# Adding two bias rows in PSUM with a matmul of ones instead of on VectorE

### What is the reference?

```python
for i in range(L):                                   # L = 4 layers
    xn = layer_norm(x, ln1_w[i], ln1_b[i])
    x = x + mha(xn, mask, in_proj_w[i], in_proj_b[i], out_proj_w[i], out_proj_b[i])
    #   mha ends in:  out @ Wo.T + bo                  <- bias bo
    xn = layer_norm(x, ln2_w[i], ln2_b[i])
    h = gelu(xn @ ffn1_w[i].T + ffn1_b[i])           # 128 -> 512
    x = x + (h @ ffn2_w[i].T + ffn2_b[i])            # 512 -> 128, <- bias b2
return layer_norm(x, final_w, final_b)
```

### Which lines change?

Before, each encoder job had two bias additions on VectorE. After, a matmul of four column groups writes the bias to `bankR` first, and the products accumulate on it. Its stationary operand is ones on 96 partitions; its moving operand holds the bias split into three bfloat16 parts, on partitions 0, 32 and 64, with zeros on the others. VectorE makes the parts of both biases once in each layer, at position 13 of its first job. The rotary jobs lose a small copy.

```diff
+                def bias_product(k):
+                    mm4(bankR[:], ones_b[0:96, :], bias_parts[0:96, k, :].unsqueeze(1).broadcast_to([96, TT, D]), stop=False)
+
                 def out_project(b, j):
                     pe.wait_ge(attnT_ready, b + j + 1)
-                    if not rope_job and j % 4 == 0:
-                        pe.wait_ge(fpack_loaded, 4 * (b + j) + 16)
+                    if not rope_job:
+                        if j % 4 == 0:
+                            pe.wait_ge(fpack_loaded, 4 * (b + j) + 16)
+                        if j % JOBS == 0:
+                            pe.wait_ge(bias_ready, (b + j) // JOBS + 1)
+                        bias_product(1)
...
-                        last = mm4(bankR[:, t * D:(t + 1) * D], attnT[:, t * P:(t + 1) * P], wo)
+                        last = mm4(bankR[:, t * D:(t + 1) * D], attnT[:, t * P:(t + 1) * P], wo, start=rope_job,
+                                   stop=(rope_job or t == TT - 1))
...
+                    if t == 0:
+                        bias_product(0)
                     for ft in range(FT):
                         last = mm4(bankR[:, t * D:(t + 1) * D], fhT[:, ft, t * P:(t + 1) * P],
                                    fp_sb[:, FP_W2 + ft * D:FP_W2 + (ft + 1) * D],
-                                   start=(ft == 0), stop=(ft == FT - 1))
+                                   start=False, stop=(t == TT - 1 and ft == FT - 1))
...
-                    v.tensor_tensor(rows, rows, o, ALU.add).then_inc(x_added, 1)
-                    dve.wait_ge(x_added, 2 * (b + j) + 1)
-                    if rope_job:
-                        v.tensor_copy(spare[:, 0:1], half[:, 0:1]).then_inc(x_added, 1)
-                    else:
-                        bo = fp_sb[:, FP_BO:FP_BO + D].unsqueeze(1).broadcast_to([P, TT, D])
-                        v.tensor_tensor(rows, rows, bo, ALU.add).then_inc(x_added, 1)
+                    v.tensor_tensor(rows, rows, o, ALU.add).then_inc(x_added, 2)
+
+                def split_biases(b, j):
+
+                    if j % JOBS == 0:
+                        dve.wait_ge(fpack_loaded, 4 * (b + j) + 16)
+                        ch = Chain(dve, bias_step, (b + j) // JOBS, 4)
+                        raw = fp_sb[0:96, FP_B2:FP_BO + D].rearrange("p (a c) -> p a c", c=D)[:, 0:3:2, :]
+                        rows = rows_of_parts[0:96]
+                        ch.link(v.tensor_scalar(bias_parts[0:96], raw, rows, None, ALU.mult))
+                        ch.link(v.scalar_tensor_tensor(out=raw, in0=raw, scalar=rows, in1=bias_parts[0:96],
+                                                       op0=ALU.mult, op1=ALU.subtract))
+                        v.tensor_copy(bias_parts[32:64], raw[32:64])
+                        ch.link(v.tensor_copy(bias_parts[64:96], raw[64:96]))
+                        ch.link(v.tensor_tensor(raw[64:96], raw[64:96], bias_parts[64:96], ALU.subtract))
+                        v.tensor_copy(bias_parts[64:96], raw[64:96]).then_inc(bias_ready, 1)
+                        ch.end()
...
-                    v.tensor_tensor(rows, rows, y, ALU.add).then_inc(f_added, 1)
-                    dve.wait_ge(f_added, 2 * (b + j) + 1)
-                    b2 = fp_sb[:, FP_B2:FP_B2 + D].unsqueeze(1).broadcast_to([P, TT, D])
-                    v.tensor_tensor(rows, rows, b2, ALU.add).then_inc(f_added, 1)
+                    v.tensor_tensor(rows, rows, y, ALU.add).then_inc(f_added, 2)
...
+            v.tensor_reduce(rows_of_parts, ident[:, 0:65:32], axis=AX.X, op=ALU.add)
```

More of the change, by code:

```diff
@@ L153, in hybrid_kernel @@
         spare = sb("spare", [P, 4])
+        bias_parts = sb("bias_parts", [P, 2, D], BF16)
+        rows_of_parts = spare[0:P, 2:3]
         OT = sb("OT", [P, QUADS, T])
@@ L257, in hybrid_kernel @@
         x_added = sem("x_added")
+        bias_step = sem("bias_step")
+        bias_ready = sem("bias_ready")
         h_ready = sem("h_ready")
@@ L1320, in attention @@
                 if not rope_job:
-                    extras += [(ffn_lns, -1, (19, 1)), (ffn_lna, -1, (21, 1)), (ffn_add, -1, (39, 1))]
+                    extras += [(split_biases, -1, (13, 1)), (ffn_lns, -1, (19, 1)), (ffn_lna, -1, (21, 1)), (ffn_add, -1, (39, 1))]
                     extras += [(lambda b, j, n=n: first_ln(b, j, n), 2, (17 + 8 * n, 1)) for n in range(2)]
```

### What did one profiled run look like?

The page is one execution under the profiler, slowest core; times in us unless marked ns, Lnnn a source line. Parts: engine busy times, 40 slices in busy tenths (PEclk is TensorE's granted clock), DMA queues, the critical chain, the costliest instruction groups (busy, mean ns, idle before and its releaser), DMA issues.

```text
span 2646.2 us, 106828 instructions
## 1 busy us (share of the span) xinstructions
PE 2269.0 (86%) x46638; PEld 1421.7 (54%) x46638; DVE 1765.9 (67%) x5525; ACT 1467.9 (55%) x2646; POOL 910.9 (34%) x1037
## 2 busy tenths in 40 slices
PE   3689899898998999989989988896898777888993
PEld 1345455555554555555555555586664444445993
DVE  6877777777777777777778886332467777773212
ACT  0356766766667666676666655543334444455451
POOL 6333334333333333333424343322322333222226
PEclk9789999999999999999999999998999888889997
DMA  4253333334233333342322220356743222113784
GB/s 116 80 153 103 117 107 96 111 110 126 88 114 112 104 113 97 110 126 89 100 77 63 72 85 24 120 164 180 198 124 86 68 66 63 59 30 120 224 232 141
DMA packets 162546, 289.02 MB, mean 109 GB/s; under 512 B 28504, under 2 KB 116312, under 8 KB 160344
## 3 DMA queue, kind: packets, MB, share of 16 engines
q1 hardware_dynamic: 153696, 264.23, 33.1%
q0 software_dynamic: 8384, 17.97, 2.5%
HBM read 227.33 MB, written 95.96 MB: 122 GB/s over the span
## 4 chain that ended last, share of the span: by engine, by line
PE 54%; DVE 20%; ACT 11%; POOL 6%; issue 4%; DMA 3%; SPq 1%; POOLq 0%; ACTq 0%; DVEq 0%
PE bank L461 21%; PE bank L570 8%; PE bank L614 8%; DVE mx L1236 6%; PE bank L760 4%; PE bank L750 4%; ACT big L841 4%; PE bank L634 3%; ACT fhT L872 2%; POOL big L1534 1%; ACT L841 1%; ACT L872 1%; PE bank L468 1%; DVE stats L923 1%; POOL fp_sb L1511 1%
## 5 line engine op out<-in xcount | busy, mean ns | idle before, releaser
L841 ACT ACTIVATE big<-bank 128x512 f32<-128x512 f32 x1600 | 925.9, 599 | 746.1 <-PE bank L461 736.6
L1236 DVE TENSOR_REDUCE mx<-bank 128x16 f32<-128x512 f32 (+1 forms) x1440 | 903.8, 655 | 380.2 <-PE bank L578 376.7
L461 PE MATMUL bank<-QS,KS 99*32 99x512 bf16 (+3 forms) x10240 | 639.0, 308 | 40.6 <-ACT big L841 33.9
L570 PE MATMUL bank<-KS,QS 96*32 96x512 bf16 (+15 forms) x10240 | 575.0, 290 | 94.2 <-DVE mx L1236 57.9
L1534 POOL TENSOR_SCALAR_AFFINE_SELECT big<-big 128x768 f32<-128x768 f32 (+1 forms) x416 | 264.3, 659 | 696.7 <-ACT big L841 696.7
L614 PE MATMUL bank<-big,V 128*9 128x512 f32 (+3 forms) x5120 | 430.5, 443 | 8.8 <-POOL big L1534 6.8
L570 PEld LDWEIGHTS bank<-KS,QS 96*32 96x32 bf16 x10240 | 238.0, 98 | 369.0 <-DVE mx L1236 153.5
L461 PEld LDWEIGHTS bank<-QS,KS 99*32 99x32 bf16 x10240 | 216.3, 99 | 202.0 <-ACT big L841 94.3
L578 PE MATMUL bank<-mask_a,ident_b 128*32 128x64 bf16 (+1 forms) x5760 | 298.5, 195 | 0.0
L909 ACT ACTIVATE big<-bank,big 128x256 f32<-128x256 f32 x368 | 151.2, 471 | 220.9 <-PE bank L750 220.8
L614 PEld LDWEIGHTS bank<-big,V 128*9 128x9 f32 x5120 | 126.7, 92 | 145.0 <-issue 79.1
(11 more groups left out here) (216 smaller groups left out, 2902.8 us busy)
## 6 DMA issues: line engine op xcount, KB each, us to landing
big<-e_pack SPq DMA_DIRECT2D x92, 578.0 KB, 4.8
QS<-part_scr SPq DMA_DIRECT2D x480, 96.0 KB
KS<-part_scr SPq DMA_DIRECT2D x480, 96.0 KB
part_scr<-parts SPq DMA_DIRECT2D x80, 384.0 KB
x_rows<-in_alibi SPq DMA_DIRECT2D x47, 384.0 KB, 5.2
y_rows<-in_alibi SPq DMA_DIRECT2D x47, 384.0 KB, 5.9
big<-x_rows SPq DMA_DIRECT2D x92, 128.0 KB, 2.6
y_rows<-big SPq DMA_DIRECT2D x92, 128.0 KB
```

Of the source, the lines that this page charges most:

```text
L461: last = mm(out[c:c + 32], stationary[:, c:c + 32], moving, start=start, stop=stop)
L570: mm(bk[h * SUB:(h + 1) * SUB, col:col + w], Q[0:ROW_MAX, 4 * quad + h, i * SUB:(i + 1) * SUB], K[0:ROW_MAX, 4 * quad + h, 0:w], start=(co ...
L841: A(dst, src, ACT.Exp).then_inc(exp_done, 1)
L1236: v.tensor_reduce(mx[:, quad, k, 0:w], src, axis=AX.X, op=ALU.max).then_inc(a_used, 1)
```

### What were the times without the change?

| | |
|---|---|
| time, median of 3 runs | 2644.23 us (2634.21 to 2648.63) |
| profiled execution | 2648.05 us, span 2646.2 us |
| PE busy | 2269.0 us, 86% of the span |
| PEld (weight loads) busy | 1421.7 us, 54% |
| DVE busy | 1765.9 us, 67% |
| ACT busy | 1467.9 us, 55% |
| POOL busy | 910.9 us, 34% |
| chain that ended last | PE 54%, DVE 20%, ACT 11% |

### What was expected?

The prediction took TensorE to bound most of an encoder job, with VectorE on the chain after the output projection. From 2644 us, 8 saved in 32 jobs and 4 added by the splits gave 2640 us, between 2627 and 2654.

### Did it help?

About level: a run takes 0.25% more time than it did.

The change takes 2650.73 us (median of 42 runs, 2643.71 to 2660.23) against 2645.43 us before (42 runs, 2634.21 to 2653.0). The ratio is 1.0025, with a 95% interval of 1.0017 to 1.0032: some 6.6 us slower by the ratio, small but clear.

The account below looks back on a forecast made before the run.

Parts of the forecast that it names:

- main chance: Whole kernel: a time within 0.5% of the kernel before, given a chance of 0.70.
- the 4 forecast: Start of each layer: splitting the biases four times on VectorE adds 4 us to the kernel.
- the 8 forecast: All 32 encoder jobs: bias products in place of VectorE additions take 8 us off the kernel.
- I estimate 1 us each on the chain: Bias split, six small VectorE operations four times: 1 us each time, some of the work absorbed.
- a net gain of 0.26 us: Each encoder job: 0.44 us added by bias products, 0.70 us saved from the output addition.
- The price of the products: TensorE, both bias products: 0.22 us of the chain each, 0.44 us a job.
- The output addition: VectorE behind the output projection: on the chain with 0.70 us, all of it saved within 1.07 us of PE idle.
- The feed-forward addition: VectorE behind the feed-forward product: off the chain, so removing its 0.69 us only lengthens VectorE's wait for TensorE.
- The rival named in the forecast: Behind the output projection: GpSimd or ScalarE ends the same waits, nothing gained, 2662 us; slower had chance 0.10.

### Why was the prediction wrong?

The forecast was 2640 us, no difference worth the name and if anything a little faster, in a range of 2627 to 2654. The time, 2650.73 us, lies in that range, and 0.25% is inside the 0.5% to which the forecast gave its main chance, but the kernel became slower, clear of the noise. That the number came so near is in part luck: the split cost some 14 us more than the 4 forecast, and the other terms gained more than the 8 forecast, so the two errors partly cancelled.

**The main cause of the outcome.** The biases are split into bfloat16 parts by VectorE at the start of each of the four layers, ahead of the last normalisation of the attention. That keeps VectorE for 3.38 us, TensorE stops for 2.84 us, and it then runs at 1.2 instead of 2.4 GHz, for about 3.5 us in layers 1 and 3 and about 7 in layers 0 and 2. The first job of a layer takes 51.8 us or more instead of 47.3. With the split in the first layer only and everything else of the change in place, the kernel took 2634.91 us, ratio to before 0.9961; with the split alone added to the kernel before, it took 2663.05 us, ratio 1.0081. The loss is the split's, and the rest of the change is a gain.

**The step that failed: "I estimate 1 us each on the chain" for the split.** It measured 4.5 us in a layer of the change, 51.82 us for the first job against 47.32 for a plain one. Three parts of the step were off.

- *The size of the work.* I took half of the columns to mean half of the 0.69 us of an addition over 512, at most 2.1 us for six operations. The two operations on 96x256 took 0.87 and 0.96 us, and the four on 32 partitions 0.28 to 0.42 each: six operations in series come to 3.38 us with their gaps.
- *Where it stands.* I called the stretch crowded and still took some of the work to be absorbed. An engine runs its list in order, so what counts is the next result that TensorE needs: the normalisation, two operations behind the split. With the split one position later, behind that normalisation, the same six operations cost 1.44 us in a layer instead of 4.5, and the kernel took 2636.99 us, ratio 0.9975 (0.9961 to 0.999). They also ran faster there, 2.52 us in all, which explains at most 0.86 of the 3.1 us.
- *The clock.* The forecast had no term for it. In layer 1, after the 2.84 us of idle time, the granted clock was 0.50 for some 3.5 us with TensorE busy all along, and it fell at this wait in each of the four layers; with the split one position later, where TensorE waited 0.94 us, it stayed at 1.00. The Trainium skill, in "TensorE: Matmul & The Clock Gate", section "What's actually happening", says that the gate sets the clock by how busy TensorE has lately been and knows only these two levels; the trace agrees. One job shows the wait without the drop: with the feed-forward bias back on VectorE, TensorE waited the same 2.84 us in layer 2, the clock stayed at 1.00, and that first job took 50.41 us, 2.90 over a plain one of 47.51. In layers 1 and 3 of the same kernel, where the clock fell behind the wait, the first jobs took 4.2 and 4.0 us over a plain one. By this one job the wait costs 2.9 us, and some 1.6 of the 4.5 us of layers 1 and 3 of the change are the clock's (1.1 to 1.3 in that other kernel); in layer 2 of the change, with the longer stretch of low clock, it is 2.5 of 5.4. In layer 0 the clock explains nothing: the kernel before lost it there too, from 168 to 178.5 us, and the change for as long in two stretches.

**The gain in a plain job: the sum was too small, and one of its reasons was false.** Forecast were 0.44 us for two bias products and 0.70 us from one addition, a net gain of 0.26 us. Measured was 0.45 us, 47.77 to 47.32.

- The price of the products was right: each takes 0.22 us of TensorE's time.
- The output addition was taken as 0.70 us, all of it on the chain. With it alone back on VectorE, a plain job took 47.59 us, so it was worth 0.49. Once TensorE no longer waits 0.67 us for the score bank, it waits 0.17 us for ScalarE: shortening the last link of a wait gained no more here than the distance to the next.
- The feed-forward addition was called off the chain, because VectorE idles soon behind it. With it alone back on VectorE a plain job took 47.50 us, so it was worth 0.40. It reached TensorE by a way that its own engine's idle time does not show: GpSimd's two masking operations took 1.63 us while this addition ran and 1.22 without it, and TensorE waited 0.3 us for them. Both came back with this addition alone, and neither with the output addition alone. This accounts for 0.3 of the 0.4; the last 0.1 I have not traced. The Trainium skill, in "SBUF — State Buffer", section "🔬 SBUF: two separate sides", says that a VectorE operation with two SBUF inputs and a GpSimd operation that reads SBUF share a pair of ports as an exclusive lock, and that the later one is blocked until the earlier is through. Both are of that kind here, and the trace agrees in direction, not quite in size: when the masking pair began, the addition had 0.55 us to run (1012.54 to 1013.09), and the pair grew by 0.41.

**The rival named in the forecast** was that TensorE takes up less of the saved time, to end at 2662 us. In kind it was right for the output addition: TensorE took up 0.49 of its 0.70 us, and ScalarE ended a wait in its place, as the rival said. But the gain did not go to nothing, the feed-forward addition brought another 0.40, and in all TensorE took up more than I had counted. The slower outcome came from the split, which I had priced with no row of its own.

**The sum, with measured sizes.** At the first job of layer 3 the kernel is 7.13 us behind. The three starts of layers 1 to 3 lost 4.05, 4.95 and 4.08 us against the same jobs before, and layer 0 was 4.63 us behind by its second job: 17.7 us. The twenty plain jobs between them gained 0.45 us each but for two (the one at the start of layer 0 gained 0.3, the one behind the start of layer 2 only 0.1), some 8.5 us; one job of the kernel before in layer 2 ran into a stretch of low granted clock of its own and took 49.92 us, which gives the change another 2.2. From there to the end of the kernel, jobs differ by some us to either side from execution to execution, and a single pair of profiles says nothing of them.

### What carries over to other kernels?

Work that is "done only once per layer" is priced like any other: find the next result behind it in that engine's list which the bounding engine needs, and add the whole series to that wait. Here four short series undid the gain of some thirty jobs, and moving them by one position, past the result that was needed, kept most of it. When TensorE bounds the kernel, price a stop of it with the stretch of low clock behind it, and before calling an operation free, look at what other engines do while it runs, not only at the idle time of its own.

### What did the runs show of the hardware that I had not expected?

- In the change, TensorE's granted clock fell to 1.2 GHz at the wait of 2.84 us four times out of four, and for three microseconds and more, though the engine was busy again at once. In layer 1 it was 0.50 from 553.3 to about 556.8 us; these are the stretches of layers 0, 2 and 3 (busy time by stretch, kernel after, granted clock third from the end):

```profile
161.00:165.50 4.50, 4.49 (x68) 3.14 (x72) 3.62 (x13) 1.79 (x3) 0.00 (x0) 0.50 0.37 77
936.30:942.00 5.70, 5.61 (x92) 3.94 (x96) 2.74 (x6) 1.79 (x3) 0.00 (x0) 0.50 0.49 100
...
1320.70:1321.40 0.70, 0.66 (x8) 0.49 (x12) 0.70 (x2) 0.00 (x0) 0.00 (x0) 0.93 0.00 0
1321.40:1322.40 1.00, 1.00 (x26) 0.70 (x29) 0.83 (x2) 0.60 (x1) 0.00 (x0) 0.50 0.55 61
```

  In layer 3 the fall came only after the transposes behind the wait, which took their usual 0.66 us. With the split one position later, TensorE waited 0.94 us in layer 1, and the clock did not fall in the 4 us behind.
- The wait does not settle it. The profiled executions of all kernels here have 17 such waits (16 of 2.84 us, one of 2.83), and the clock fell during 16 of them or within 2 us behind; the seventeenth, with the feed-forward bias back on VectorE, passed without a fall. And the kernel before has a fall with no long wait: in its layer 2 TensorE had waited only 0.67 and 0.40 us, and its clock was low for some 7 us. That is the plain job of 49.92 us.

```profile
987.50:994.00 6.50, 6.03 (x68) 2.62 (x71) 3.59 (x6) 2.15 (x5) 1.22 (x2) 0.50 0.72 212
```

- The same operations of VectorE, on the same data, took other times by where they stood: 0.873 and 0.961 us (median of four each) in the change, 0.600 and 0.504 one position later. In the change, GpSimd was writing bfloat16 parts and then masking during both; in the later place it was masking alone, and was through before the second had run half its time. That GpSimd is the cause is not shown: nothing but the place was changed, and no run took one of its operations away.
